# Sorting edges in columns of 128 in place of 125: 782 scatters in 46 groups of 17

### What is the reference?

```python
edge_index = jnp.stack([src, dst])
deg = jnp.maximum(jax.ops.segment_sum(jnp.ones(dst.shape, jnp.float32), dst, num_segments=3125), 1.0)
deg_isqrt = deg ** (-0.5)
x = _layernorm(x + _L0_gnn_ref(edge_type_12, edge_index, x, ...), axis=-1)   # mean per relation and node, times W[r]
x = _layernorm(x + _L1_gnn_ref(x, edge_index, ...), axis=-1)                 # nodes and edges as rows, batch norms
x = _layernorm(x + _L2_gnn_ref(x, src, dst, deg_isqrt[:, None], node_vec1, ...), axis=-1)
x = _layernorm(x + _L3_gnn_ref(edge_index, x, ...), axis=-1)
return x
```

### Which lines change?

The edges are laid out in 782 columns of 128 lanes, padded on the host to 784 columns so that the columns can be transposed in eight equal parts. The padding edges carry the destination 32*128, whose block is none of the 25. A group is 17 columns, and there are 46 groups; the one-hot tiles that count relations are made in four parts of 4, 4, 4 and 5 columns in place of five parts of 4. The last scatter covers 32 lanes. Lanes without an edge, which fetched row 0 of P, fetch row 3125, a row of zeros behind the 3125 nodes; for that the second of four passes over the loaded slots becomes two.

```diff
@@ -21,9 +21,12 @@
 P = 128
 NB = (N + P - 1) // P
 NP = NB * P
-ET = 125
-IT = E // ET
-GT = 20
+ET = 128
+IT = 782
+IC = 784
+REST = E - (IT - 1) * ET
+GT = 17
+QUADS = ((0, 4), (4, 4), (8, 4), (12, 5))
 IG = IT // GT
 GE = GT * ET
 BINS = NB * NB
...
@@ -293,8 +296,8 @@
         idx = sm.take(ET, 2 * GT, i32).rearrange("p (b n) -> p b n", b=2)
         rec = sm.take(ET, 2 * GT * 4, i32).rearrange("p (b n k) -> p b n k", b=2, k=4)
         junk2 = rw.take(ET, 2 * ET).rearrange("p (b e) -> p b e", b=2)
-        ohL = rw.take(ET, 2 * 4 * P, f16).rearrange("p (b k n) -> p b k n", b=2, k=4)
-        ohC = rw.take(ET, 2 * 4 * NB * R, f16).rearrange("p (b k n) -> p b k n", b=2, k=4)
+        ohL = rw.take(ET, 2 * 5 * P, f16).rearrange("p (b k n) -> p b k n", b=2, k=5)
+        ohC = rw.take(ET, 2 * 5 * NB * R, f16).rearrange("p (b k n) -> p b k n", b=2, k=5)
         dloc_i = sm.take(ET, GT, i32)
         dloc = sm.take(ET, GT)
         ckey = sm.take(ET, GT)
...
@@ -528,16 +531,23 @@
 
             pool.wait_ge(S("filled"), 16)
             after(pool, "gate")
-            with pool.Fori(0, IG // 2) as i:
+
+            def scatter(g, b, edges):
+
+                pool.wait_ge(S("idx_ready"), g + 1)
+                pool.wait_ge(S("gate"), g + 1)
+                nc.gpsimd.tensor_tensor(gate[0:1, 0:1], gate[0:1, 1:2], gate[0:1, 2:3],
+                                        ALU.add).then_inc(S("gate"), 1)
+                for k in range(GT):
+                    lanes = edges if k == GT - 1 else ET
+                    nc.gpsimd.indirect_dma_start(
+                        out=slots, out_offset=bass.IndirectOffsetOnAxis(ap=idx[0:lanes, b, k:k + 1], axis=0),
+                        in_=rec[0:lanes, b, k, :], in_offset=None).then_inc(S(f"scattered{b}"), 16)
+            with pool.Fori(0, IG // 2 - 1) as i:
                 for b in range(2):
-                    pool.wait_ge(S("idx_ready"), i * 2 + b + 1)
-                    pool.wait_ge(S("gate"), i * 2 + b + 1)
-                    nc.gpsimd.tensor_tensor(gate[0:1, 0:1], gate[0:1, 1:2], gate[0:1, 2:3],
-                                            ALU.add).then_inc(S("gate"), 1)
-                    for k in range(GT):
-                        nc.gpsimd.indirect_dma_start(
-                            out=slots, out_offset=bass.IndirectOffsetOnAxis(ap=idx[:, b, k:k + 1], axis=0),
-                            in_=rec[:, b, k, :], in_offset=None).then_inc(S(f"scattered{b}"), 16)
+                    scatter(i * 2 + b, b, ET)
+            scatter(IG - 2, 0, ET)
+            scatter(IG - 1, 1, REST)
             if stage == "A":
                 return
 
...
@@ -856,18 +866,18 @@
             def type_onehots(b, g):
 
                 gs = bass.ds(g * GT, GT)
-                wait_count(dve, S("c_oh"), g * 5)
+                wait_count(dve, S("c_oh"), g * 4)
                 V.tensor_single_scalar(dloc_i, dst_c[:, gs], P - 1, op=ALU.bitwise_and).then_inc(S("c_key"), 1)
                 V.scalar_tensor_tensor(out=ckey, in0=dbf[:, gs], scalar=float(R), in1=typ_c[:, gs], op0=ALU.mult, op1=ALU.add)
                 dve.wait_ge(S("c_key"), g * 2 + 1)
                 V.tensor_copy(dloc, dloc_i).then_inc(S("c_key"), 1)
                 dve.wait_ge(S("c_key"), g * 2 + 2)
-                for q in range(5):
-                    wait_count(dve, S("c_mm"), g * 5 + q - 1)
-                    for k in range(4):
-                        V.tensor_scalar(ohL[:, (b + q) % 2, k], iotah[0:ET, 0:P], dloc[:, q * 4 + k:q * 4 + k + 1], None, ALU.is_equal)
-                    for k in range(4):
-                        last = V.tensor_scalar(ohC[:, (b + q) % 2, k], iotah[0:ET, :], ckey[:, q * 4 + k:q * 4 + k + 1], None, ALU.is_equal)
+                for q, (at, count) in enumerate(QUADS):
+                    wait_count(dve, S("c_mm"), g * 4 + q - 1)
+                    for k in range(count):
+                        V.tensor_scalar(ohL[:, q % 2, k], iotah[0:ET, 0:P], dloc[:, at + k:at + k + 1], None, ALU.is_equal)
+                    for k in range(count):
+                        last = V.tensor_scalar(ohC[:, q % 2, k], iotah[0:ET, :], ckey[:, at + k:at + k + 1], None, ALU.is_equal)
                     last.then_inc(S("c_oh"), 1)
 
             dve.wait_ge(S("tri"), 2)
...
@@ -973,8 +983,9 @@
 
             dve.wait_ge(S("rrec_in"), 16)
             rr_f = rrec.rearrange("p (n k) -> p n k", k=4)
-            for k in range(2):
-                V.tensor_scalar(frow[:, k], rr_f[:, :, k], 0.0, None, ALU.max).then_inc(S("frow"), 1)
+            V.tensor_scalar(frow[:, 0], rr_f[:, :, 0], 0.0, None, ALU.max).then_inc(S("frow"), 1)
+            link(V.tensor_scalar(frow[:, 1], rr_f[:, :, 1], 0.0, float(N + 1), ALU.is_lt, ALU.mult))
+            V.tensor_tensor(frow[:, 1], frow[:, 1], rr_f[:, :, 1], ALU.add).then_inc(S("frow"), 1)
             for k in range(2, 4):
                 V.tensor_copy(frow[:, k], rr_f[:, :, k]).then_inc(S("frow"), 1)
             V.tensor_copy(rowst.rearrange("p c e -> p (c e)"), rr_f[:, :, 2]).then_inc(S("rows_s"), 1)
...
@@ -1669,10 +1680,10 @@
                     last = nc.tensor.matmul(ps[0:ET, 5 + b, k * NB:(k + 1) * NB], ohT[:, b, k * ET:(k + 1) * ET],
                                             cg[:, b, k * NB:(k + 1) * NB], start=True, stop=True)
                 last.then_inc(S("looked"), 1)
-                for q in range(5):
-                    pe.wait_ge(S("c_oh"), g * 5 + q + 1)
-                    for k in range(4):
-                        last = nc.tensor.matmul(ps[:, 7, 0:NB * R], ohL[:, (b + q) % 2, k], ohC[:, (b + q) % 2, k], start=False, stop=False)
+                for q, (_, count) in enumerate(QUADS):
+                    pe.wait_ge(S("c_oh"), g * 4 + q + 1)
+                    for k in range(count):
+                        last = nc.tensor.matmul(ps[:, 7, 0:NB * R], ohL[:, q % 2, k], ohC[:, q % 2, k], start=False, stop=False)
                     last.then_inc(S("c_mm"), 1)
             clear(7)
             for b in range(2):
...
@@ -2004,11 +2015,15 @@
     from concourse.bass_utils import run_bass_kernel_spmd
 
     a = {k: np.asarray(v) for k, v in inputs.items()}
+
+    def columns(v, empty):
+
+        return np.ascontiguousarray(np.concatenate([v, np.full(IC * ET - E, empty, v.dtype)]).reshape(IC, ET).T)
     arrays = {
         "xT": np.ascontiguousarray(a["x"].T),
-        "src_c": np.ascontiguousarray(a["src"].reshape(IT, ET).T),
-        "dst_c": np.ascontiguousarray(a["dst"].reshape(IT, ET).T),
-        "typ_c": np.ascontiguousarray(a["edge_type_12"].reshape(IT, ET).T),
+        "src_c": columns(a["src"], 0),
+        "dst_c": columns(a["dst"], 32 * P),
+        "typ_c": columns(a["edge_type_12"], 0),
     }
     g = a["L1_gnn_W_gconv"]
     weights = [a["L0_gnn_root"], a["L1_gnn_W_unite"][:D], a["L1_gnn_W_unite"][D:], g[:D], g[D:],
```

More of the change, by code:

```diff
@@ L215, in build @@
         slots = dram("slots", [RC * P * P, 4], i32)
-        keyrow_d = dram("keyrow_d", [IT, ET], f16)
-        dbrow_d = dram("dbrow_d", [IT, ET], bf16)
+        keyrow_d = dram("keyrow_d", [IC, ET], f16)
+        dbrow_d = dram("dbrow_d", [IC, ET], bf16)
         bins_d = dram("bins_d", [3, BINS])
@@ L279, in build @@
         rn, rr, rw = Region(NR), Region(RW), Region(WK)
-        src_c, dst_c, typ_c = (rn.take(ET, IT, i32) for _ in range(3))
-        dbf, sbf, key = (rn.take(ET, IT) for _ in range(3))
+        src_c, dst_c, typ_c = (rn.take(ET, IC, i32) for _ in range(3))
+        dbf, sbf, key = (rn.take(ET, IC) for _ in range(3))
         C = F[0:NB, 0:(IT + 1) * NB].rearrange("p (t s) -> p t s", s=NB)
@@ L341, in build @@
         fill = F[:, 0:RC * P * 4].bitcast(i32)
-        posA = F[0:ET, RC * P * 4:RC * P * 4 + 2 * IT].bitcast(i32).rearrange("p (k n) -> p k n", k=2)
+        posA = F[0:ET, RC * P * 4:RC * P * 4 + 2 * IC].bitcast(i32).rearrange("p (k n) -> p k n", k=2)
         iota_f = F[:, 19000:19000 + NB * R]
@@ L353, in build @@
         dlm, same = NR[:, 2 * RC * P:2 * RC * P + NT], NR[:, 2 * RC * P + NT:2 * RC * P + 2 * NT]
-        keyst = WK[0:IT // 8, 0:8 * ET // 2 + 4].bitcast(f16)[:, 0:8 * ET].rearrange("r (c e) -> r c e", c=8)
-        dbst = WK[0:IT // 8, 1024:1024 + 8 * ET // 2 + 4].bitcast(bf16)[:, 0:8 * ET].rearrange("r (c e) -> r c e", c=8)
-        rows8 = IT // 8
+        keyst = WK[0:IC // 8, 0:8 * ET // 2 + 4].bitcast(f16)[:, 0:8 * ET].rearrange("r (c e) -> r c e", c=8)
+        dbst = WK[0:IC // 8, 1024:1024 + 8 * ET // 2 + 4].bitcast(bf16)[:, 0:8 * ET].rearrange("r (c e) -> r c e", c=8)
+        rows8 = IC // 8
         basis = WK[0:BASES, 2000:2000 + D * D]
@@ L609, in _ @@
             sp.wait_ge(S("rows_t"), 2 * 8)
-            rows = IT // 8
+            rows = IC // 8
             sp.dma_start(keyrow_d.rearrange("(c r) e -> r c e", r=rows), keyst).then_inc(S("rows_out"), 16)
```

### Where does the old version spend its time?

How to read it: one execution, slowest core, us unless ns; L and a number is a source line. 1 busy time by engine, 2 the same in 40 slices (tenths; PEclk the granted TensorE clock), 3 DMA queues, 4 the chain that set the end, 5 groups by cost and what they waited for, 6 DMA issues and landing times. The chain is left out here.

```text
span 6108.4 us, 124685 instructions
## 1 busy us (share of the span) xinstructions
PE 3699.5 (61%) x25739; PEld 2411.2 (39%) x25792; DVE 3802.2 (62%) x15318; ACT 977.6 (16%) x2590; POOL 3001.7 (49%) x3363
## 2 busy tenths in 40 slices
PE   3544444445555555556727777766777778667666
PEld 1433333333444444443225555532555554322222
DVE  7755565657999999985625555534666664442332
ACT  1000000001111111110002222211544440000000
POOL 0688888885666666662777777710333330000000
PEclk9999999997555555556756767687899985578888
DMA  1111111116444444464538888983666765357766
GB/s 39 27 26 26 27 27 27 27 32 134 117 118 117 117 117 118 117 104 140 199 103 258 258 258 259 246 251 128 190 194 194 195 179 122 90 227 316 281 257 247
DMA packets 899070, 902.34 MB, mean 148 GB/s; under 512 B 333619, under 2 KB 802547, under 8 KB 898651
## 3 DMA queue, kind: packets, MB, share of 16 engines
q1 hardware_dynamic: 587670, 684.02, 35.5%
q0 software_dynamic: 93040, 100.96, 9.4%
q10 hardware_dynamic: 218240, 115.91, 6.5%
HBM read 641.55 MB, written 257.96 MB: 147 GB/s over the span
## 5 line engine op out<-in xcount | busy, mean ns | idle before, releaser
L538 POOL DMA_INDIRECT slots<-small x800 | 999.2, 1249 | 239.1 <-issue 239.1
L579 POOL DMA_INDIRECT F<-p_d,srci x832 | 823.2, 989 | 221.7 <-issue 190.7
L570 POOL DMA_INDIRECT F<-y_d,NR x832 | 804.6, 967 | 222.7 <-issue 191.9
L1669 PE MATMUL ps<-WK 25*125 25x25 f32 x1600 | 343.6, 381 | 404.5 <-DVE WK L883 404.5
L1801 PE MATMUL ps<-WK,xb 128*64 128x512 bf16 (+3 forms) x2057 | 513.4, 373 | 123.2 <-DVE rest L1195 46.9
L1064 DVE SCALAR_TENSOR_TENSOR WK<-WK,ps 128x128 f32<-128x128 f32 x1407 | 478.5, 340 | 65.4 <-PE ps L1726 59.8
L1669 PEld LDWEIGHTS ps<-WK 25*125 25x125 f32 x1600 | 338.8, 326 | 425.9 <-DVE WK L883 220.4
L1745 PE MATMUL ps<-WK 128*128 128x64 f32 x1664 | 408.3, 427 | 135.9 <-issue 93.9
L1955 PE MATMUL ps<-F,WK 128*128 128x64 bf16 x4224 | 404.8, 220 | 82.3 <-DVE WK L1046 36.9
L1726 PE MATMUL ps<-WK 128*128 128x128 bf16 x1407 | 186.0, 310 | 435.9 <-DVE WK L1069 435.9
L587 POOL TENSOR_TENSOR WK<-WK 128x256 bf16<-128x256 f32 x208 | 148.2, 712 | 599.1 <-ACT WK L1547 599.0
(11 more groups left out here) (383 smaller groups left out, 7692.5 us busy)
## 6 DMA issues: line engine op xcount, KB each, us to landing
WK<-A_sd SPq DMA_DIRECT2D x125, 832.0 KB, 7.8
WK<-A_sd SPq DMA_DIRECT2D x125, 768.0 KB, 7.7
WK<-dlrow_d SPq DMA_DIRECT2D x624, 128.0 KB, 3.2
A_sd<-WK SPq DMA_DIRECT2D x804, 64.0 KB
WK<-A_ds SPq DMA_DIRECT2D x50, 832.0 KB, 7.8
h_d<-WK ACTq DMA_DIRECT2D x208, 192.0 KB
WK<-h_d SPq DMA_DIRECT2D x208, 192.0 KB, 3.7
g_d<-WK POOLq DMA_DIRECT2D x208, 192.0 KB
```

What stands on the lines that cost most here:

```text
L538: nc.gpsimd.indirect_dma_start(out=slots, out_offset=bass.IndirectOffsetOnAxis(ap=idx[:, b, k:k + 1], axis=0), in_=rec[:, b, k, :], in_off ...
L570: nc.gpsimd.indirect_dma_start(out=l_y[:, n % 4, k, :], out_offset=None, in_=table, in_offset=bass.IndirectOffsetOnAxis(ap=yidx[:, n * H + ...
L579: nc.gpsimd.indirect_dma_start(out=pgr[:, n % 3, k, :], out_offset=None, in_=p_d, in_offset=bass.IndirectOffsetOnAxis(ap=srci[:, n * H + k ...
L1669: last = nc.tensor.matmul(ps[0:ET, 5 + b, k * NB:(k + 1) * NB], ohT[:, b, k * ET:(k + 1) * ET], cg[:, b, k * NB:(k + 1) * NB], start=True, ...
```

### How long did it take before?

| | before |
|---|---|
| time, median of 3 runs | 6110.94 us (6107.94 to 6112.71) |
| the profiled execution, its own time | 6110.07 us |
| its span in the profile | 6108.4 us |
| busy: PE, PEld, DVE, ACT, POOL | 61%, 39%, 62%, 16%, 49% |
| scatters of the sort (POOL, L538) | 800, first at 173.8 us, last at 1419.5 us |
| gathers of products (POOL, L570) | 832, first at 1454.8 us, last at 2748.7 us |

### What was predicted before the run?

GpSimd's stream of scatters was taken to set the pace; fewer, cheaper scatters save 198 us, with the rest 200 us, giving 5911 us, range 5890 to 6096 (faster 0.90, same 0.06, slower 0.04).

### Did it help?

Run time went down by 2.8%.

The changed kernel takes 5937.41 us in the median of four runs (5934.07 to 5944.28), against 6111.82 us (6107.94 to 6113.96) for the kernel before: a ratio of 0.9717, 95% interval 0.9700 to 0.9734. That is 174 us less; 200 us were forecast. The profiled execution took 5934.07 us with a span of 5932.4 us.

A forecast was written before the change was run, and what follows sets the result against it.

The forecast's parts named there:

- the 240 ns: Gap between a 125-lane scatter (1187 ns median) and a 128-lane gather (946 ns), blamed on the 125 lanes as likelier.
- the direction: Rival for the scatters' extra 240 ns: writing rather than fetching costs it; held less likely than lanes, no chance given.
- an unchanged price (6091 us): Case where each scatter costs as before: the change saves only 20 us, giving 6091 us; no separate chance given.
- The 18 scatters fewer: The forecast counted 12 fewer scatters up to VectorE's last index, 748 against 760, worth 18.6 us at the old price.
- What is on the path: Scatters up to the group two before VectorE's last index count; GpSimd's last two groups are hidden behind the following chain.
- VectorE kept pace: In each group of scatters, VectorE's work was to shrink from 21.4 to some 18.4 us, against 22.3 for GpSimd.
- the price after: Each scatter, with issue, was to cost 1.308 us: 748 of them against 760 at 1.548 us saves 198 us.
- the 1.548 of the forecast: Price of one scatter in the kernel before: 1249 ns busy plus 299 ns of issue, 1.548 us.
- strongest way to slower: 128 lanes put every scatter into stalls, doubling the 62 ns of mean over median: 46 us against 20, 6137 us.
- The start: Before the scatters, shorter scans and a first lookup of 17 columns were to give about 3 us.
- The row of zeros: One more VectorE pass over the loaded slots, before the gathers, was to cost 1 us.

### Why the prediction held, and where its sum was off

**The main cause is the number of lanes of a scatter, and it was named.** The forecast took the 240 ns between a scatter of 125 lanes (1187 ns) and a gather of 128 (946 ns) as the price of 125 lanes rather than of the direction. No row of the trace before told the two apart, as the gathers differ in both, so the choice was a bet, and the range up to 6096 us had room for an unchanged price (6091 us) as well. The runs made since show it: with three idle lanes added to the 800 scatters of the kernel before, and nothing else of the change, the median of a scatter fell to 976 ns and the time to 0.9736 of before, 161 of the 174 us by ratio; with the changed kernel's scatters cut to 125 lanes the median went back to 1187 ns and the time to 0.9978. The 18 scatters fewer and the rest of the change make up only that 0.22%, about 13 us.

The property that counts is the length of the equal shares into which the lanes divide, lanes / k with k the largest divisor up to 16: in one kernel with lane counts from 64 to 128, 122 lanes (shares of 61) cost 1661 ns, 125 lanes (shares of 25) 1202, 120 and 128 lanes (shares of 8) 982 and 983. The packets show these shares. From 500 to 1100 us the kernel before moved its records in packets of 400 B, 25 records of 16 B (1935 of them for 389 scatters, 5 each), and the changed kernel in packets of 128 B, 8 records (7184 for 450, 16 each). The Trainium skill, "DMA: Bandwidth & Descriptors", "Why a DMA increments its semaphore by 16 and not by 1", says that a DMA goes to the largest number of engines up to 16 that divides the slowest dimension of both its access patterns. By that rule 125 lanes go to 5 engines and 128 to 16, and the packets agree in number; that each share had an engine of its own is not seen in them, and why a longer share takes GpSimd longer is not shown.

**What is on the path was read rightly.** The forecast counted the scatters only to the group that VectorE's last index waits for, not to the last scatter. After the change VectorE waits 4.72 us for the scatters before its last index at 1165.24 us, and the load of the slots follows 77.9 us behind it, against 78.8 us before; GpSimd's last two groups again end inside that chain, its last scatter starting at 1212.2 us. VectorE kept pace as forecast, with some 18 us of work in a group of 22.7 us (17 x 1.338; the forecast wrote 22.3 us for this group, where 17 of its 1.308 us make 22.2).

**The step that was mis-sized is the price after.** The forecast put 1.308 us on a scatter with its share of everything between two of them, by giving it a gather's median and keeping the old excess of the mean over the median. Measured from the first scatter to the last index, it is 1000.8 us / 748 = 1.338 us: the median is 959 ns and not 947, and the mean lies 75 ns over the median where it lay 62. Measured the same way the scatter before took 1181.4 us / 760 = 1.554 us and not the 1.548 of the forecast, so the price fell by 216 ns and not by 240. That stretch gained 180.5 us in place of 198.

The excess of the mean over the median goes by the lanes and not by the groups. These are the rows for the scatters (busy us, mean ns) of the kernel before with three idle lanes, and then of the changed kernel cut to 125 lanes:

```profile
L542 POOL DMA_INDIRECT slots<-small x800 | 841.3, 1052 | 238.0 <-issue 238.0
```

```profile
L543 POOL DMA_INDIRECT slots<-small x782 | 973.5, 1245 | 233.0 <-issue 233.0
```

With medians of 976 and 1187 ns the excess is 76 ns with 128 lanes in groups of 20 and 58 ns with 125 lanes in groups of 17, against 75 ns with 128 lanes in groups of 17 and 62 ns with 125 lanes in groups of 20. The forecast's strongest way to slower, that 128 lanes would double the stalls behind this excess, came true in this small part: 13 ns, some 10 us over 748 scatters. The added stalls are short ones: 178 of the 782 scatters lie 60 to 150 ns over the median, where 29 of 800 did before. What they wait for is not known.

More than half of the excess, 33 of 59 us, lies in 46 long scatters that exceed the median by 0.6 us or more, about one in each group. These did not grow: before, 40 of them made up 34 of 50 us. The timeline of the kernel after shows two, at some 1.6 to 1.7 us, beside VectorE's pass L893, which compares the group's block numbers with the numbers of the partitions (start us, us, engine, line):

```profile
598.52 1.62 POOL L543 DMA_INDIRECT slots<-small  x1 [0.30 <-issue]
598.67 1.34 DVE L893 TENSOR_SCALAR WK<-RW,pcol 25x2176 f32<-25x2176 bf16 x1
...
622.37 1.67 POOL L543 DMA_INDIRECT slots<-small  x1 [0.30 <-issue]
621.86 1.34 DVE L893 TENSOR_SCALAR WK<-RW,pcol 25x2176 f32<-25x2176 bf16 x1 [0.65 <-DVE small L917]
```

In both groups the long scatter overlaps the pass, and costs 0.66 to 0.71 us over the median; 45 of the 46 do. That the pass holds GpSimd up is argued from the coincidence; no run took the pass away.

**Smaller terms.** The start gained 9.4 us and not 3: VectorE's first pass, which waits for the loads of the edges, now in 128 partitions, began 7.3 us earlier, which the forecast had not counted. With columns of 125 the first scatter came at 173.8 and 174.2 us, with columns of 128 at 164.4 and 165.3, whatever the lanes of the scatter. The row of zeros for lanes without an edge, which takes one more VectorE pass over the loaded slots, was put at 1 us, and the stretch from their load to the first gather lost 3.1: the added VectorE pass over 128x896 values took 1.75 us where the passes beside it take 0.96, and the load ahead of it landed 1.3 us later. With the 0.9 us gained between the last index and that load and the 11.8 us below, these terms make up the way from the 200 us forecast to the 176 us of the profile.

**What stays open.** From the first gather to the end the profiled execution after is 11.8 us longer, and the forecast had nothing there. None of it lies in the gathers. From the first start to the last the 832 of the products took 1293.9 us before and 1294.0 after, and the 832 of P, the second layer's first product, which fetch the row of zeros, 1160.6 and 1159.9. On the chip of the later runs, where 13 runs of the kernel before spread from 6117 to 6133 us, the kernel with three idle lanes, which has no row of zeros, needed 4669.8 us from the first gather to the end. Two kernels with that row, the changed kernel with 125 lanes and the one with lane counts from 64 to 128, both of which leave edges out, needed 4677.2 and 4681.8 there. So something of the change may cost some 10 us in this part, but with one execution of each and a spread of that size it is not shown.

### What carries over to other kernels?

Give an indirect DMA a number of lanes that is a multiple of 16 or of a number just below, and pad with idle lanes rather than stop at a count like 122 or 125, whose largest divisors up to 16 are 2 and 5: here three lanes that carry nothing made 800 scatters cheaper by some 0.2 us each. Where two kinds of the same instruction in one profile differ by a fifth in their minimum, ask which of their shapes differ before the change is priced by its count. Count the repeated step only as far as the consumer that waits for it; the last two groups of a double-buffered stream were hidden here.

### What did the runs show that was not expected?

The DMA engines' own work fell more than GpSimd's. In the same stretch of 600 us (500 to 1100 us), GpSimd's queue by packets, MB and share of 16 engines' time, before and then after:

```profile
q0 software_dynamic: 12384, 1.22, 8.0%
```

```profile
q0 software_dynamic: 14368, 0.95, 2.6%
```

With 389 scatters in the first and 450 in the second, a scatter of 125 lanes took 0.080 x 16 x 600 / 389 = 2.0 us of the engines' time, one of 128 lanes 0.55 us. The 5 packets with the records of 125 lanes took 0.55 us of the 2.0, at 111 ns each; 11 further packets of 100 B, which a scatter of 128 lanes lacks, took 1.3 us, and what they carry the trace does not tell. The 16 packets of 128 B took 27 ns each. With the lanes alone exchanged it went the same way: 2.4% with the idle lanes in the kernel before, 8.3% with 125 lanes in the changed kernel. This did not set the pace here: GpSimd waited for nothing but its issue between two scatters, and its queue took no more than 8.3% of the engines' time.
